# Reciprocal standard deviations by a power of -0.5 on GpSimd, in place of a square root on ScalarE and a reciprocal on VectorE

## The chip, the cores and the metric

The kernel runs on one core of one Trainium2 chip. The metric is the device time in microseconds of one execution. The profiler records one execution; its times count from the first instruction.

## What is computed

An input x of 128 batches (one to a partition), 32 steps and 128 features passes through a conditional mixture of experts. The two reciprocal standard deviations of the text are the two `rsqrt` here: one to a token, one to a batch and feature.

```python
mu = x.mean(-1, keepdims=True); var = x.var(-1, keepdims=True)
h = (x - mu) * jax.lax.rsqrt(var + 1e-05) * ln_g + ln_b
m_t = h.mean(1, keepdims=True); v_t = h.var(1, keepdims=True)
h_norm = (h - m_t) * jax.lax.rsqrt(v_t + 1e-08)
se = subj_emb[subject_ids]
hyp = relu(se @ hyp_w1 + hyp_b1) @ hyp_w2 + hyp_b2
sty = relu(hyp @ sty_w1 + sty_b1) @ sty_w2 + sty_b2
gamma, beta = jnp.split(sty, 2, axis=-1)
h = h_norm * (softplus(gamma) + 1e-08)[:, None, :] + beta[:, None, :]
probs = softmax(h_flat @ router_w)          # 8 experts, the best 2 are used
...
return x + y.reshape(x.shape)
```

## The kernel before, in words

Each engine has a program of its own, written out by hand, and waits on named semaphores; the order of the instructions in each program is the order of the work. `settle` issues an instruction and then waits for its completion.

The layer normalisation works on four chunks of eight steps (LOAD_T = 8). For each chunk VectorE (DVE) waits for the chunk of X, takes statistics (`layer_stats`, L535 to L546, which ends by raising `var_ready`) and one chunk later normalises the first four steps (`layer_norm`, L549 to L556). Between the chunks 1 and 0 stands the copy of the transposed subject embedding (L563). ScalarE (ACT) takes the square root of the variance, eight values to a partition (`layer_sd`, L416, which raises `sd_ready`); DVE makes the reciprocal (L552) and the product of mean and reciprocal (L553, which raises `rsd_ready`); then DVE does four steps of the chunk (L555) and ScalarE the other four (L421). Among these, ScalarE runs the biases and Relu of the small style network (L428, L432, L436).

The instance normalisation follows. The sum over the steps is made by TensorE (PE, L783) for five chunks of four steps and by DVE (L573) for three; DVE centres Z (L579), ScalarE squares it (L450), TensorE (L799) and DVE (L592, L594) sum again. L597 and L598 make the variance, 128x128, and raise `vt_ready`. ScalarE takes its square root (L452, `sdt_ready`), DVE the reciprocal (L600), and L602 to L604 make the coefficients; L604 raises `norm_ready`. Then DVE and GpSimd (POOL) make H from Z: DVE five chunks (L609, L610), GpSimd three (L346, L347). Routing (DVE, with TensorE), the scatter of the tokens by indirect transfers (GpSimd, L352), 71 tiles of 128 rows through the two expert products (TensorE L876 and L885), the return of their rows by indirect transfers (L384) and the output follow.

GpSimd's program before `norm_ready`: constants (L309 to L312), a wait for the index transfer, the indirect gather of the subject embedding (L314), more constants (L316 to L339), and then the wait for `norm_ready`. In the tile `st` the rows are mean 0, variance 1, standard deviation 2, its reciprocal 3; in `co` the variance is 2, the standard deviation 3, its reciprocal 4.

Of the kernel before, what the change touches and what calls it, by code (L numbers as in the profile page):

```python
# [15 lines left out]
B, T, D = 128, 32, 128  # L16
E, FF = 8, 512
SE, SH, S2 = 64, 128, 64
P = 128
# [8 lines left out]
LOAD_T = 8  # L28
# [44 lines left out]
def conditional_moe_kernel(nc, x, ids, ln_g, ln_b, subj_emb, hyp_w1, hyp_b1, hyp_w2, hyp_b2,  # L73
                           sty_w1, sty_b1, sty_w2, sty_b2, router_w, exp_w1, exp_b1, exp_w2, exp_b2, out):
    fp32, i32 = mybir.dt.float32, mybir.dt.int32
    ALU, ACT, AX = mybir.AluOpType, mybir.ActivationFunctionType, mybir.AxisListType

    ctx = ExitStack()
    with ctx:
        def sb(name, shape, dt=fp32):  # L80
            return ctx.enter_context(nc.sbuf_tensor(name, shape, dt))

        def sem(name):
# [36 lines left out]
        stats = sb("stats", [P, T, 6])  # L120
        st = sb("st", [P, 6, T])
        gam = sb("gam", [P, 4, D])
        co = sb("co", [P, 10, D])
        CO_A, CO_C = 8, 9
        mk = sb("mk", [P, TOPK, T * E])
# [61 lines left out]
        var_ready, sd_ready, rsd_ready, z_ready, z_act, mean_ps = (  # L187
            sem(n) for n in ("var_ready", "sd_ready", "rsd_ready", "z_ready", "z_act", "mean_ps"))
        zc_ready, sq_ready, var_ps, vt_ready, sdt_ready = (
            sem(n) for n in ("zc_ready", "sq_ready", "var_ps", "vt_ready", "sdt_ready"))  # L190
# [108 lines left out]
        def _(pool):  # L299
            steps = [0]  # L300

            def settle(ins):

                steps[0] += 1
                ins.then_inc(pool_step, 1)
                pool.wait_ge(pool_step, steps[0])
# [3 lines left out]
            pool.affine_select(out=ident[:, :], in_=ident[:, :], compare_op=ALU.not_equal, fill=1.0,  # L310
                               base=0, pattern=[[-1, P]], channel_multiplier=1).then_inc(ident_ready, 1)
            pool.memset(ones[:, :], 1.0).then_inc(ident_ready, 1)  # L312
            pool.wait_ge(ids_in, 16)
            pool.indirect_dma_start(out=se[:, :], out_offset=None, in_=subj_emb[:, :],  # L314
                                    in_offset=bass.IndirectOffsetOnAxis(ap=idx[:, 0:1], axis=0)).then_inc(se_in, 16)
# [21 lines left out]


            settle(pool.iota(H[:, :, D + 1:D + 2].bitcast(i32), [[1, T], [0, 1]], base=0, channel_multiplier=T))  # L339


            pool.wait_ge(norm_ready, 1)
            for n in range(H_DVE, NCH):
                t = slice(4 * n, 4 * n + 4)
# [59 lines left out]
        @block.scalar  # L404
        def _(act):
            act.dma_start(idx[:, :], ids.rearrange("(b a) -> b a", a=1)).then_inc(ids_in, 16)
            act.dma_start(w_hyp1[:, :], hyp_w1).then_inc(style_in, 16)
            act.dma_start(w_hyp2[:, :], hyp_w2).then_inc(style_in, 16)
            act.dma_start(w_sty1[:, :], sty_w1).then_inc(style_in, 16)
            act.dma_start(w_sty2[:, :], sty_w2).then_inc(style_in, 16)  # L410


            def layer_sd(c):
                t = slice(c * LOAD_T, (c + 1) * LOAD_T)
                act.wait_ge(var_ready, c + 1)
                act.activation(st[:, 2, t], st[:, 1, t], ACT.Sqrt).then_inc(sd_ready, 1)  # L416

            def layer_norm(c):
                act.wait_ge(rsd_ready, c + 1)
                for t in range(c * LOAD_T + LOAD_T // 2, (c + 1) * LOAD_T):  # L420
                    last = act.activation(Z[:, t, :], X[:, t, :], ACT.Identity, scale=st[:, 3, t:t + 1], bias=st[:, 5, t:t + 1])  # L421
                last.then_inc(z_act, 1)


            layer_sd(0)
            act.wait_ge(style_in, 16 * 8)
            act.wait_ge(hyp1_ps, 1)
            act.activation(hyp1T[:, :], pHyp1, ACT.Relu, bias=b_hyp1[:, :]).then_inc(hyp1_sb, 1)  # L428
            layer_sd(1)
            layer_norm(0)  # L430
            act.wait_ge(hyp2_ps, 1)
            act.activation(hyp2T[:, :], pHyp2, ACT.Identity, bias=b_hyp2[:, :]).then_inc(hyp2_sb, 1)  # L432
            layer_sd(2)
            layer_norm(1)
            act.wait_ge(sty1_ps, 1)
            act.activation(sty1T[:, :], pSty1, ACT.Relu, bias=b_sty1[:, :]).then_inc(sty1_sb, 1)  # L436
            layer_sd(3)
            layer_norm(2)
            layer_norm(3)

            act.wait_ge(sty_ps, 1)
            act.activation(gam[:, 0, :], pSty[:, 0:D], ACT.Abs).then_inc(act_step, 1)
            act.wait_ge(act_step, 1)
            act.activation(gam[:, 1, :], gam[:, 0, :], ACT.Exp, scale=-1.0).then_inc(act_step, 1)
            act.wait_ge(act_step, 2)
            act.activation(gam[:, 2, :], gam[:, 1, :], ACT.Ln, bias=1.0).then_inc(gamma_ln, 1)

            for n in range(NCH):
                act.wait_ge(zc_ready, n + 1)
                act.activation(Q[:, 4 * n:4 * n + 4, :], Q[:, 4 * n:4 * n + 4, :], ACT.Square).then_inc(sq_ready, 1)  # L450
            act.wait_ge(vt_ready, 1)
            act.activation(co[:, 3, :], co[:, 2, :], ACT.Sqrt).then_inc(sdt_ready, 1)  # L452


            def turned_out(chunks):
                for n in chunks:
                    act.wait_ge(hT_ps, n + 1)
                    act.activation(Q[:, 4 * n:4 * n + 4, :], pHT[n % 4].rearrange("p (t d) -> p t d", d=P), ACT.Copy).then_inc(hT_sb, 1)  # L458


            def exponentials(g):
                te = slice(T0[g] * E, T0[g + 1] * E)
                t = slice(T0[g], T0[g + 1])
                act.wait_ge(d_ready, g + 1)
                act.activation(rt[:, 1, te], rt[:, 0, te], ACT.Exp)
                act.wait_ge(second_ready, g + 1)
                act.activation(rs[:, 8, t], rs[:, 2, t], ACT.Exp).then_inc(exp_ready, 1)


            act.wait_ge(var_ps, 1)  # L470
            act.wait_ge(vt_ready, 1)
            act.wait_ge(b1_ps, 1)
            act.activation(B1[:, :], pB1, ACT.Copy).then_inc(b1_sb, 1)
            turned_out(range(TURNED_AHEAD))
            exponentials(0)
            turned_out(range(TURNED_AHEAD, NCH))
            exponentials(1)
            act.wait_ge(tiles_ready, GROUPS)
            act.wait_ge(b1_sb, 1)

            def bias_at(i):
                return act.value_load(bias_of[0:1, bass.ds(i, 1)], min_val=0, max_val=(E - 1) * FC)


            ahead = {}

            def step(turn, k):
                i = turn * RING + k  # L490
                if is_tile(i - 1):
                    b = ahead.pop(k - 1, None) if k > 0 else None
                    if b is None:
                        b = bias_at(i - 1)
                    if later(i, 3):
                        act.wait_ge(y_ps, i - 2)
                    for c in range(FC):
                        if c % 2 == 0:
                            act.wait_ge(hid_ps, 2 * i - 1 + c // 2)
                            act.sem_inc(to_bias, 1)  # L500
                        last = act.activation(hid[:, (k - 1) % 2, c, :], pHid[(k - 1) % 2][:, c // 2, c % 2, :], ACT.Relu, bias=B1[:, bass.ds(b + c, 1)])  # L501
                    last.then_inc(hid_sb, 1)
                if is_tile(i) and k < RING - 1:
                    ahead[k] = bias_at(i)
                if is_tile(i - 3):
                    m = (k - 3) % RING
                    act.wait_ge(y_sum, i - 2)
                    act.activation(y[:, m, :], y[:, m, :], ACT.Copy, scale=tile_in[:, m, D:D + 1]).then_inc(y_sb, 1)  # L508

            each_tile(act, NT + 3, step)  # L510

        @block.vector
        def _(dve):
            steps = [0]

            def settle(ins):

                steps[0] += 1
                ins.then_inc(dve_step, 1)
                dve.wait_ge(dve_step, steps[0])  # L520
# [7 lines left out]
            V = nc.vector  # L528
            MEAN, VAR, SD, RSD, TMP, MRSD = range(6)
# [19 lines left out]
            def layer_norm(c):  # L549
                t = slice(c * LOAD_T, (c + 1) * LOAD_T)  # L550
                dve.wait_ge(sd_ready, c + 1)
                settle(V.reciprocal(st[:, RSD, t], st[:, SD, t]))  # L552
                V.scalar_tensor_tensor(st[:, MRSD, t], st[:, MEAN, t], -1.0, st[:, RSD, t], ALU.mult, ALU.mult).then_inc(rsd_ready, 1)  # L553
                for t in range(c * LOAD_T, c * LOAD_T + LOAD_T // 2):
                    last = V.tensor_scalar(Z[:, t, :], X[:, t, :], st[:, MEAN, t:t + 1], st[:, RSD, t:t + 1], ALU.subtract, ALU.mult)  # L555
                last.then_inc(z_ready, 1)  # L556
# [11 lines left out]
            MZ, VZ, VT, SDT, RT, GG, MT, G2 = range(8)  # L568
# [28 lines left out]
            settle(V.scalar_tensor_tensor(co[:, VT, :], co[:, VZ, :], 1.0 / T, co[:, G2, :], ALU.mult, ALU.mult))  # L597
            V.tensor_scalar(co[:, VT, :], co[:, VT, :], EPS_IN, None, ALU.add).then_inc(vt_ready, 1)  # L598
            dve.wait_ge(sdt_ready, 1)
            settle(V.reciprocal(co[:, RT, :], co[:, SDT, :]))  # L600

            V.tensor_tensor(co[:, CO_A, :], co[:, GG, :], co[:, RT, :], ALU.mult)  # L602
            settle(V.tensor_tensor(co[:, CO_C, :], co[:, MT, :], co[:, RT, :], ALU.mult))
            V.tensor_tensor(co[:, CO_C, :], co[:, CO_C, :], pSty[:, D:2 * D], ALU.add).then_inc(norm_ready, 1)  # L604
# [318 lines left out]
```

## Time and profile before

| | |
|---|---|
| median of 3 runs | 272.63 us (272.1 to 272.82) |
| profiled execution, span from the first to the last instruction | 272.0 us |
| busy: PE, PE weight load | 186.6 us (69%), 171.4 us (63%) |
| busy: DVE, ACT, POOL | 169.4 us (62%), 136.1 us (50%), 154.6 us (57%) |
| DMA | 27.93 MB, mean 103 GB/s |

The profile gives no other time for the profiled execution than its span, which lies 0.6 us under the median. Busy time counts the instructions of an engine, not its waits. "The chain that ended last" is followed back from the last instruction: at each step to what released it, or to the instruction before it on its engine. "Issue" is time in which an engine waited for nothing that the profile shows. In a timeline, the brackets behind a row give the idle time of the engine just before it and what ended that.

### The profile page before, as it was taken

The page shows a single profiled execution, that of the slowest core. Times are in us where ns is not written, and L with a number is a line of the kernel's source. Part 1 is how long each engine was busy: PE and PEld are TensorE (multiplying, and loading weights), DVE is VectorE, ACT ScalarE, POOL GpSimd, SP SyncE. Part 2 cuts the span into 40 slices and gives each one's busy share as a digit, 9 for nine tenths or more (in the row PEclk, how much of TensorE's full clock was granted, in tenths as well). Part 3 has the DMA queues.
Part 4 walks back from the last instruction along what each step waited for, and adds up shares of the span by engine and source line. Part 5 has one row for each costly group of instructions (what it writes and reads, how often), then busy time and mean ns, then how long its engine had stood idle before and what let it go on. Part 6 is the DMA issues. An engine that isn't in the chain of part 4 may idle for free.

```text
span 272.0 us, 6162 instructions
## 1 busy us (share of the span) xinstructions
PE 186.6 (69%) x1351; PEld 171.4 (63%) x1351; DVE 169.4 (62%) x528; ACT 136.1 (50%) x409; POOL 154.6 (57%) x186
## 2 busy tenths in 40 slices
PE   0085451869510896799994998978999999993000
PEld 0041221869510895799994997867999999993000
DVE  0698999983496564366672475544767676650383
ACT  1067830231100375387782686555877878783000
POOL 1500007606777777777777777777777775465000
PEclk9998586555555599799996899999999999999555
DMA  5689600000112443432323223232333231110797
GB/s 159 204 267 334 165 0 1 0 2 29 50 49 70 108 100 91 115 93 64 79 58 94 77 69 77 74 73 79 107 98 97 78 98 41 40 35 6 259 365 301
DMA packets 24361, 27.93 MB, mean 103 GB/s; under 512 B 4948, under 2 KB 16503, under 8 KB 24338
## 3 DMA queue, kind: packets, MB, share of 16 engines
q1 hardware_dynamic: 19394, 18.99, 25.0%
q0 software_dynamic: 4352, 8.50, 9.4%
q10 hardware_dynamic: 592, 0.20, 0.3%
q14 instruction: 17, 0.14, 0.2%
q8 instruction: 6, 0.10, 0.2%
HBM read 16.12 MB, written 12.01 MB: 103 GB/s over the span
## 4 chain that ended last, share of the span: by engine, by line
PE 33%; POOL 20%; DVE 19%; DMA 13%; issue 8%; SPq 3%; ACT 2%; ACTq 0%; POOLq 0%; DVEq 0%
PE ps L876 14%; PE ps L885 12%; POOL rows L352 12%; POOL results L384 7%; PE ps L821 3%; DMA Q<-results 3%; DVE H L610 2%; DMA se<-in_L_cond_subj_emb_dram,idx 2%; DVE H L609 2%; DMA idx<-in_itok_B_dram 2%; DMA tile_in<-rows 2%; DMA rows<-H,place 2%; PE ps L868 2%; DVE Q L579 2%; DMA results<-y,tile_in 2%
## 5 line engine op out<-in xcount | busy, mean ns | idle before, releaser
L501 ACT ACTIVATE hid<-ps,B 128x128 f32<-128x128 f32 x284 | 81.9, 368 | 57.7 <-PE ps L876 57.5
L384 POOL DMA_INDIRECT results<-y,tile_in x71 | 73.1, 1030 | 27.9 <-issue 16.8
L352 POOL DMA_INDIRECT rows<-H,place x64 | 64.6, 1009 | 29.3 <-issue 16.5
L876 PE MATMUL ps<-hT,w_tile 128*128 128x128 f32 x568 | 80.1, 287 | 0.0
L885 PE MATMUL ps<-w_tile,hid 128*128 128x128 f32 x568 | 77.1, 280 | 0.1
L876 PEld LDWEIGHTS ps<-hT,w_tile 128*128 128x128 f32 x568 | 73.1, 201 | 1.1 <-issue 0.2
L885 PEld LDWEIGHTS ps<-w_tile,hid 128*128 128x128 f32 x568 | 71.2, 197 | 0.3 <-issue 0.3
L731 DVE COPY w_tile<-W 128x512 f32 x71 | 33.2, 468 | 33.6 <-issue 33.6
L756 DVE TENSOR_TENSOR y<-ps,B 128x128 f32<-128x128 f32 x71 | 20.6, 290 | 20.6 <-PE ps L885 16.4
L508 ACT ACTIVATE y<-y,tile_in 128x128 f32<-128x128 f32 x71 | 28.6, 403 | 5.8 <-issue 1.2
L868 PE MATMUL ps<-ident,tile_in 128*128 128x128 f32 x71 | 20.6, 291 | 15.6 <-DMA tile_in<-rows 15.5
L732 DVE COPY w_tile<-W 128x512 f32 x71 | 30.9, 435 | 0.0
L746 DVE COPY hT<-ps 128x128 f32<-128x128 f32 x71 | 20.3, 286 | 13.5 <-PE ps L868 12.1
L346 POOL TENSOR_TENSOR H<-Z,co 128x512 f32<-128x512 f32 x3 | 5.1, 1710 | 31.8 <-DVE co L604 31.8
L868 PEld LDWEIGHTS ps<-ident,tile_in 128*128 128x128 f32 x71 | 10.5, 148 | 17.9 <-issue 17.1
L815 PE MATMUL ps<-ident,H 128*128 128x128 f32 x32 | 8.8, 430 | 9.4 <-DVE H L610 9.4
L458 ACT ACTIVATE Q<-ps 128x512 f32<-128x512 f32 x8 | 4.8, 595 | 20.4 <-PE ps L815 20.4
L821 PEld LDWEIGHTS ps<-w_router,Q 128*128 128x128 f32 x64 | 14.5, 333 | 0.2 <-issue 0.2
L821 PE MATMUL ps<-w_router,Q 128*128 128x8 f32 x64 | 13.9, 348 | 0.0
L815 PEld LDWEIGHTS ps<-ident,H 128*128 128x128 f32 x32 | 6.7, 246 | 10.3 <-issue 7.1
L766 DVE TENSOR_TENSOR Z<-Z,Q 128x512 f32<-128x512 f32 x8 | 5.5, 688 | 9.2 <-DMA Q<-results 9.2
L799 PE MATMUL ps<-Q,ident 128*128 128x512 f32 x10 | 7.2, 894 | 5.2 <-ACT Q L450 5.2
(161 smaller groups left out, 136.0 us busy)
## 6 DMA issues: line engine op xcount, KB each, us to landing
tile_in<-rows SPq DMA_DIRECT2D x71, 65.0 KB, 1.9
X<-in_x_dram SPq DMA_DIRECT2D x4, 512.0 KB, 7.5
W<-in_L_cond_exp_w_dram SPq DMA_DIRECT2D x1, 2048.0 KB, 9.6
Z<-results SPq DMA_DIRECT2D x8, 256.0 KB, 5.7
Q<-results SPq DMA_DIRECT2D x8, 256.0 KB, 5.9
out_dram<-X SPq DMA_DIRECT2D x8, 256.0 KB, 5.9
results<-y,tile_in POOLq DMA_INDIRECT x71, 2.3
rows<-H,place POOLq DMA_INDIRECT x64, 2.4
```

The source lines that it names most:

```text
L352: pool.indirect_dma_start(out=rows[:, :], out_offset=bass.IndirectOffsetOnAxis(ap=place[:, k, t:t + 1], axis=0), in_=H[:, t, :], in_offset ...
L384: pool.indirect_dma_start(out=results[:, :], out_offset=bass.IndirectOffsetOnAxis(ap=tile_in[:, k, D + 1:D + 2].bitcast(i32), axis=0), in_ ...
L501: last = act.activation(hid[:, (k - 1) % 2, c, :], pHid[(k - 1) % 2][:, c // 2, c % 2, :], ACT.Relu, bias=B1[:, bass.ds(b + c, 1)])
L508: act.activation(y[:, m, :], y[:, m, :], ACT.Copy, scale=tile_in[:, m, D:D + 1]).then_inc(y_sb, 1)
L731: V.tensor_copy(w1_tile[:, k % 4, :], W1[:, bass.ds(w, FF)])
L732: V.tensor_copy(w2_tile[:, k % 4, :], W2[:, bass.ds(w, FC * D)]).then_inc(weights_ready, 1)
L746: V.tensor_copy(hT[:, k % 2, :], pTile[k % 2]).then_inc(tile_sb, 1)
L756: V.tensor_tensor(y[:, m, :], pY[m % 2], B2[:, bass.ds(w // FC, D)], ALU.add).then_inc(y_sum, 1)
L821: last = mm(pLogit[0 if t < T0[1] else 1][:, t * E:(t + 1) * E], Q[:, t, :], w_router[:, :], start=True, stop=True)
L868: nc.tensor.transpose(pTile[k % 2], tile_in[:, k, 0:D], ident[:, :]).then_inc(tile_ps, 1)
L876: last = mm(pHid[k % 2][:, c // 2, c % 2, :], w1_tile[:, k % 4, c * P:(c + 1) * P], hT[:, k % 2, :], start=True, stop=True)
L885: last = mm(pY[k % 2], hid[:, k % 2, c, :], w2_tile[:, k % 4, c * D:(c + 1) * D], start=(c == 0), stop=(c == FC - 1))
```

## The change

A tile `neg_half` of 128x128 is filled with -0.5 on GpSimd. GpSimd raises the variance to that power by one two-operand instruction, once for each of the four chunks (128x8) and once for the 128x128 variance, and raises the semaphores that ScalarE raised. The square roots on ScalarE and the reciprocals on DVE go.

```diff
+        neg_half = sb("neg_half", [P, D])
...
             pool.memset(ones[:, :], 1.0).then_inc(ident_ready, 1)
+            settle(pool.memset(neg_half[:, :], -0.5))
+
+            def layer_rsd(c):
+                t = slice(c * LOAD_T, (c + 1) * LOAD_T)
+                pool.wait_ge(var_ready, c + 1)
+                pool.tensor_tensor(st[:, 3, t], st[:, 1, t], neg_half[:, 0:LOAD_T], ALU.pow).then_inc(sd_ready, 1)
+
             pool.wait_ge(ids_in, 16)
...
             settle(pool.iota(H[:, :, D + 1:D + 2].bitcast(i32), [[1, T], [0, 1]], base=0, channel_multiplier=T))
-
+            for c in range(T // LOAD_T):
+                layer_rsd(c)
+
+
+            pool.wait_ge(vt_ready, 1)
+            pool.tensor_tensor(co[:, 4, :], co[:, 2, :], neg_half[:, :], ALU.pow).then_inc(sdt_ready, 1)
 
             pool.wait_ge(norm_ready, 1)
...
-            def layer_sd(c):
-                t = slice(c * LOAD_T, (c + 1) * LOAD_T)
-                act.wait_ge(var_ready, c + 1)
-                act.activation(st[:, 2, t], st[:, 1, t], ACT.Sqrt).then_inc(sd_ready, 1)
-
...
-            layer_sd(0)
...
-            layer_sd(1)
...
-            layer_sd(2)
...
-            layer_sd(3)
...
-            act.wait_ge(vt_ready, 1)
-            act.activation(co[:, 3, :], co[:, 2, :], ACT.Sqrt).then_inc(sdt_ready, 1)
-
...
                 dve.wait_ge(sd_ready, c + 1)
-                settle(V.reciprocal(st[:, RSD, t], st[:, SD, t]))
...
             dve.wait_ge(sdt_ready, 1)
-            settle(V.reciprocal(co[:, RT, :], co[:, SDT, :]))
-
             V.tensor_tensor(co[:, CO_A, :], co[:, GG, :], co[:, RT, :], ALU.mult)
```

## Rows read from the trace of the kernel before

**Rows 1.** The page, part 4: the chain that ended last, shares of the span by engine.
```profile
PE 33%; POOL 20%; DVE 19%; DMA 13%; issue 8%; SPq 3%; ACT 2%; ACTq 0%; POOLq 0%; DVEq 0%
```

**Rows 2.** The chain in order of time, layer normalisation: start us, length us, what.
```profile
14.07 0.12 DVE st L552
14.20 0.02 issue
...
21.70 0.12 DVE st L552
...
22.05 3.19 ACT Z L421 x8
...
25.27 2.73 DVE co L573
```

**Rows 3.** The chain in order of time, around the 128x128 variance.
```profile
40.05 0.24 DVE co L598
...
40.31 0.32 ACT co L452
...
40.66 0.96 DVE co L600
...
41.64 0.29 DVE co L602
...
42.17 0.30 DVE co L604
...
42.49 0.70 DVE H L609
```

**Rows 4.** Stretches: us, length, busy by engine, granted clock, DMA share, GB/s.
```profile
42.50:55.00 12.50, 7.61 (x35) 6.84 (x35) 12.33 (x11) 2.69 (x4) 9.57 (x6) 0.51 0.00 0
```

**Rows 5.** Timeline of ScalarE: start us, length us, instruction.
```profile
4.17 1.28 ACT L416 ACT_TABLE_LOAD   x1 [4.02 <-issue]
...
34.81 1.28 ACT L452 ACT_TABLE_LOAD   x1
```

**Rows 6.** Timeline of GpSimd.
```profile
7.01 1.15 POOL L314 DMA_INDIRECT se<-in_L_cond_subj_emb_dram,idx  x1 [5.27 <-DMA idx<-in_itok_B_dram]
...
8.95 0.29 POOL L321 TENSOR_SCALAR_AFFINE_SELECT lower<-lower 128x128 f32<-128x128 f32 x1
9.21 0.12 POOL L323 IOTA at_i<- 128x1 int32 x1
...
10.60 0.26 POOL L339 IOTA H<- 128x32 int32 x1
42.61 1.69 POOL L346 TENSOR_TENSOR H<-Z,co 128x512 f32<-128x512 f32 x1 [31.75 <-DVE co L604]
44.38 1.51 POOL L347 TENSOR_TENSOR H<-H,co 128x512 f32<-128x512 f32 x1
...
50.91 1.51 POOL L347 TENSOR_TENSOR H<-H,co 128x512 f32<-128x512 f32 x1
```

**Rows 7.** Timeline of DVE.
```profile
8.99 0.27 DVE L546 TENSOR_TENSOR st<-st 128x8 f32<-128x8 f32 x1
...
13.79 0.28 DVE L563 COPY seT<-ps 64x128 f32<-64x128 f32 x1 [2.06 <-PE ps L775]
...
23.18 0.17 DVE L553 SCALAR_TENSOR_TENSOR st<-st 128x8 f32<-128x8 f32 x1
...
25.27 2.73 DVE L573 TENSOR_REDUCE co<-Z 128x128 f32<-128x1536 f32 x1 [0.69 <-ACT Z L421]
...
49.74 1.64 DVE L610 TENSOR_TENSOR H<-H,co 128x512 f32<-128x512 f32 x1
...
51.30 1.67 DVE L609 TENSOR_TENSOR H<-Z,co 128x512 f32<-128x512 f32 x1
```

**Rows 8.** The tile st: instructions by line, duration ns min/median/max, start of the first and last.
```profile
L546 DVE TENSOR_TENSOR st<-st x4: 166/166/273, 9.0 to 21.5; 128x8 f32<-128x8 f32 x4
...
L552 DVE RECIPROCAL st<-st x4: 185/194/194, 14.0 to 23.0; 128x8 f32<-128x8 f32 x4
```

## The prediction

> **What bounds the kernel now.** I read the page first: the chain that ended last has no engine as its owner, PE holds 33% of it, POOL 20%, DVE 19% [rows 1]. So the kernel is a sequence of stages, and the question is whether the edited instructions lie on that sequence. The chain in order of time answers it. There are two places. From 14.07 us, behind the copy of the transposed subject embedding, DVE is the chain: the reciprocals of L552 stand in it three times (at 14.07, 17.89 and 21.70 us), each 0.12 us and a gap of 0.02 us, and ScalarE's eight normalisations follow up to 25.24 us [rows 2]. The four square roots of L416 are not in the chain. Later, at 40 us, DVE's L598 hands the variance to ScalarE, the square root takes 0.32 us, DVE's reciprocal 0.96 us, and the coefficient of L602 starts at 41.64 us [rows 3]. This second place is wholly serial: no other engine has work for that stretch, and everything behind it (H, routing, the scatter, the expert tiles, the output) takes its data from it. No later transfer starts by a clock of its own, so what is gained or lost here should reach the end one for one. The longer or shorter pause for TensorE costs no speed of its own either: in the stretch that follows the granted clock is 0.51 already, which is its lower level, 1.2 GHz [rows 4].
>
> **What the change removes.** First the table loads. ScalarE's load for the last square root runs at 34.81 us for 1.28 us and is over 4.2 us before the variance is there [rows 5, 3]. The load ahead of the first square root runs at 4.17 us, when nothing waits for ScalarE; the first Relu will want a load in its place. So the loads that go are worth nothing. The four small square roots lie beside DVE's work and are worth nothing as well; their cover is DVE's next block of statistics, four microseconds long. What counts:
> - three reciprocals of L552 with their gaps: 3 x 0.14 = 0.42 us, on the chain [rows 2]. The fourth is beside ScalarE's normalisations.
> - the stretch from the end of L598 (40.05 + 0.23 = 40.28 us) to the start of L602 (41.64 us): 1.36 us, on the chain [rows 3].
>
> So at most 1.78 us goes, and the replacement has to fit into that.
>
> **What it adds.** A fill of neg_half and its wait stand ahead of the gather L314. GpSimd sits idle for 5.27 us there, waiting for the index transfer, so a fill of some 0.2 us is free [rows 6]. Then come four powers of 128x8 and one of 128x128, all behind the last iota (L339, done at 10.86 us) and ahead of the wait for norm_ready, after which GpSimd does its part of H. What is queued behind the last power is only that part, which needs norm_ready anyway. No DMA and nothing on SP's queue moves.
>
> The handovers: GpSimd starts 0.14 us after DVE's L604 ended (42.47 to 42.61 us) [rows 3, 6]; the way back is in no row, and I take 0.08 us, the gap between dependent GpSimd instructions at 44.30 us; together 0.22 us.
>
> **The price of a power** is in no row; everything hangs on it. I call the 128x128 one p and a 128x8 one s.
> - Lower end: a power costs no more than a multiply. GpSimd's 128x512 multiply shows 1.69 us and the add at 50.91 us shows 1.51 us, but DVE's two-operand instructions wait alternately with them: DVE's L609 takes 0.70 us alone [rows 3] and 1.67 us beside the add, ending at 52.97 us [rows 7], 0.55 us after the add ended. So they take turns. The DVE instruction before that one ended at 51.38 us, which leaves 52.42 - 51.38 = 1.04 us for the add itself, 2.0 ns a column. With a fixed part of 0.17 us (the 128x8 instructions of DVE, and about GpSimd's small ones) p = 0.17 + 128 x 2.0 ns = 0.43 us and s = 0.19 us.
> - Upper end: code that spends on every single column what GpSimd's smallest instruction spends on its one column, 0.12 us (the 128x1 iota, L323 [rows 6]): p = 15.4 us, s = 1.0 us.
> - Taken: the two ends are far apart, so I lean on the row nearest in kind, a hard function against an easy one of the same shape. On DVE a reciprocal costs 0.953 us for 128x128 and 0.194 us for 128x8, 6.3 ns a column; a multiply 0.29 and 0.166 us, 1.0 ns a column [rows 3, 8]. That is a factor of 6. A power is a logarithm, a multiply and an exponential; with each of the two functions as dear as a reciprocal that makes 6 + 1 + 6 = 13 multiplies, 13 x 2.0 = 26 ns a column: **p = 0.17 + 3.33 = 3.5 us, s = 0.38 us**. It is an estimate, and the weakest number here.
>
> **Where the small powers end up.** Powers 0 and 1 have cover: DVE has 2.06 us of idle time before the seT copy at 13.79 us [rows 7]; the first starts at about 10.9 us and the second at about 11.9 us. Power 2 is issued when DVE goes on with L553 and L555 of the chunk before; its result is needed four microseconds later. Power 3 likewise, with less room: ScalarE covers DVE by the 0.69 us that DVE waits ahead of L573, and L553 at 23.18 us must be done when ScalarE's second block starts, 22.05 + 1.60 = 23.65 us, which leaves 0.3 us, 0.44 us with the reciprocal gone [rows 7, 2].
>
> Do the engines disturb each other on the way? The rows say yes for two-operand instructions: besides the H stretch, L546 took 0.27 us instead of 0.17 us just once, at 8.99 us, and ended 0.02 us after the affine select that ran from 8.95 to 9.24 us [rows 6, 7, 8]. I therefore charge power 2 in full, s, to DVE, and power 3 with max(0, s - 0.44) = 0. The Trainium skill, SBUF — State Buffer, section "SBUF: two separate sides", speaks against this change in the same sense: VectorE and GpSimd hold one port pair under an exclusive lock for a whole instruction, and the other engine stops fully. By that rule the sum below stands; without it, it would be 0.38 us less. The 0.27 us row agrees with the rule, while no row shows whether L555, with one tensor operand, is stopped too.
>
> **The sum.** Second place: p + 0.22 - 1.36 = 3.5 + 0.22 - 1.36 = +2.36 us. First place: -0.42 + 0.38 = -0.04 us. Together +2.3 us. The profiled execution has a span of 272.0 us, the median of the runs is 272.63 us; the 0.6 us lies outside the span or between runs, and I add to the median: 272.63 + 2.32 = **275.0 us**. The general form is: change = p + s - 1.56 us, and another s - 0.44 us where s is above 0.44 us.
>
> **The rivals.**
> - *A power as cheap as a multiply: faster.* The place is the serial stretch at 40 us; p = 0.43 us replaces 1.14 us, and three reciprocals go: 0.43 + 0.19 - 1.56 = -0.94 us, 271.7 us, and 271.5 us if DVE isn't stopped at power 2. It decides where p + s is below 1.56 us; for a gain beyond 0.3% it must be below 0.74 us. For it: GpSimd's fixed part is small, its one-operand instructions take 0.12 to 0.3 us. Against it: it leaves no room for a function at all. Chance 0.2.
> - *A power of 0.7 to 2.4 us with its small ones: nothing to be measured.* The removed reciprocal and square root are paid for by one instruction about as long: 271.8 to 273.4 us. For it: ScalarE and DVE together need 1.28 us for the same two functions. Against it: they have hardware for them, and GpSimd needs twice DVE's time even for an add (1.04 against 0.6 us). Chance 0.18.
> - *Code that walks the columns: far slower.* With p = 15.4 us and s = 1.0 us both small powers show in the first place too: 15.4 + 1.0 - 1.56 + 0.6 = +15.4 us, 288 us. The case begins at p = 8 us, 280 us. For it: no other arithmetic row of GpSimd has a function in it. Chance 0.16.
> - *The change doesn't do what it says* (the power in another form, more instructions than one): it would show as p again and is shared among these cases.
> - My forecast, p between 2 and 8 us: 273.5 to 280 us, chance 0.46.
>
> **How the numbers follow.** A measurement of this kernel tells about 0.3%, 0.8 us, from no change. Faster 0.2 is the cheap case; same 0.18 the middle one; slower 0.46 + 0.16 = 0.62. Most of the chance lies on one side, but the cheap case is too likely to be left out: the range begins at 271.4 us, its end without a stop of DVE, and reaches into the dear case, to p of about 10 us, 282.5 us; some 6% lies below and 13% above. The predicted time is that of the likeliest case, 275.0 us.
>
> **What would show it.** In the changed profile: the GpSimd row of the 128x128 power, 3.5 us (0.43 in the cheap case, 15 in the dear one), and the time from the end of L598 to the coefficient behind it, 3.7 us in place of 1.36 us; the 128x8 rows, 0.38 us each; ScalarE without the load of 34.8 us and nothing earlier for that; ScalarE's first block of eight normalisations at 22.05 us, moved by less than 0.1 us; DVE's L555 behind power 2 longer by about s. From the coefficient to the end the distance, 230 us, should stay within 0.5 us. The prediction is wrong if p is below 2 us or above 8 us, if the later stages don't carry the shift, or if a power's first use takes longer than the next ones.

## The result and the profile after

The changed kernel takes 292.82 us (median of 4 runs, 292.24 to 294.33) against 272.61 us before; the ratio is 1.0749 with an interval of 1.072 to 1.0778, 19.6 to 21.2 us more. The forecast was 275.0 us with a range up to 282.5 us: the sign was right, the size was not. In every run that has both figures, the time of an execution lies 1.7 to 2.9 us above its span. The profiled execution of before, of 272.0 us, has no time on record, and the other spans of that kernel on record are 268.3 to 271.3 us; so that execution was probably longer than most, and the two profiled spans differ by 18.2 us where the two medians differ by 20.2 us.

The page of the changed kernel, parts 1 and 4: the span, the busy time of each engine, and the chain that ended last by engine.

```profile
span 290.2 us, 6157 instructions
PE 186.1 (64%) x1351; PEld 171.5 (59%) x1351; DVE 167.6 (58%) x523; ACT 132.5 (46%) x402; POOL 182.3 (63%) x192
...
PE 35%; POOL 23%; DVE 20%; DMA 11%; issue 7%; ACT 2%; SPq 1%; ACTq 0%; POOLq 0%; DVEq 0%
```

GpSimd's busy time went from 154.6 to 182.3 us, and its share of the chain from 20% to 23% [rows 1]. Where those 27.7 us lie is shown by GpSimd's groups (line, operation, shapes and count, then busy us and mean ns, then idle time before and its releaser):

```profile
L353 POOL TENSOR_TENSOR co<-co,neg_half 128x128 f32<-128x128 f32 x1 | 20.8, 20779 | 17.0 <-DVE co L598 17.0
L319 POOL TENSOR_TENSOR st<-st,neg_half 128x8 f32<-128x8 f32 x4 | 6.8, 1705 | 4.6 <-DVE st L547 4.5
```

Those are the five powers. The chain in order of time answers to [rows 3]:

```profile
39.47 0.24 DVE co L598
39.70 0.07 issue
39.77 20.79 POOL co L353
60.56 0.02 issue
60.58 0.29 DVE co L600
```

From the end of L598 (39.70 us) to the first coefficient (L600 of the new kernel, 60.58 us) it takes 20.88 us in the place of 1.36 us: 19.52 us more, in one instruction. The handovers are 0.07 and 0.03 us. No other engine has work to speak of in that stretch, and TensorE's granted clock behind it is what it was, 0.50 against 0.51 [rows 4]. It stays the same in the stages that follow, too: in steps of 50 us from the first coefficient on it is 0.50, 0.94, 0.93 and 1.00 after, and 0.51, 0.94, 0.93 and 1.00 before. The stretch of the power and the first 12.5 us behind it (stretches: us, length, busy by engine, granted clock, DMA share, GB/s):

```profile
39.70:60.58 20.88, 0.00 (x0) 0.00 (x0) 0.00 (x0) 0.20 (x1) 20.78 (x1) 0.53 0.00 0
...
60.60:73.10 12.50, 6.79 (x30) 6.01 (x31) 12.29 (x12) 1.84 (x4) 9.64 (x6) 0.50 0.00 0
```

In the layer normalisation, the stretch from the seT copy to L573 is 13.53 to 24.70 us, 11.17 us; before it was 13.79 to 25.27 us, 11.48 us [rows 2, 7]. So the small powers gained 0.31 us there. That is a gain and a loss. Up to DVE's third block of L555 the way is 0.72 us shorter (13.79 to 21.93 us before, 13.53 to 20.95 us after); from there to L573 it is 0.41 us longer, because of one wait. DVE's timeline before:

```profile
21.54 0.17 DVE L546 TENSOR_TENSOR st<-st 128x8 f32<-128x8 f32 x1
21.62 0.19 DVE L552 RECIPROCAL st<-st 128x8 f32<-128x8 f32 x1
21.85 0.17 DVE L553 SCALAR_TENSOR_TENSOR st<-st 128x8 f32<-128x8 f32 x1
21.93 1.11 DVE L555 TENSOR_SCALAR Z<-X,st 128x128 f32<-128x128 f32 x4
```

And after:

```profile
17.31 0.16 DVE L553 SCALAR_TENSOR_TENSOR st<-st 128x8 f32<-128x8 f32 x1
17.38 1.11 DVE L555 TENSOR_SCALAR Z<-X,st 128x128 f32<-128x128 f32 x4
...
20.80 0.17 DVE L547 TENSOR_TENSOR st<-st 128x8 f32<-128x8 f32 x1
20.88 0.16 DVE L553 SCALAR_TENSOR_TENSOR st<-st 128x8 f32<-128x8 f32 x1
20.95 1.11 DVE L555 TENSOR_SCALAR Z<-X,st 128x128 f32<-128x128 f32 x4
22.82 0.17 DVE L553 SCALAR_TENSOR_TENSOR st<-st 128x8 f32<-128x8 f32 x1 [0.76 <-POOL st L319]
```

The gain: from the last instruction of the statistics (L546 before, L547 after) to L553 it was 0.31 us with the reciprocal between them and is 0.08 us without. That is 0.23 us for each of the three, more than the 0.14 us that the chain shows for a reciprocal and its gap [rows 2], because L553 now starts before the instruction ahead of it has ended (20.88 us against 20.80 + 0.17 = 20.97 us).

The loss: the last power (21.04 to 22.79 us) was not ready when DVE was, and DVE sat idle for 0.76 us. The four L555 rows at 17.38 us lie beside the third power (17.47 to 19.22 us) and took 1.11 us, what they take elsewhere: DVE wasn't stopped.

A second small thing on ScalarE (timeline): with no early square root, the first table load waits until the style network's first product is there.

```profile
14.81 1.28 ACT L435 ACT_TABLE_LOAD   x1 [14.65 <-PE ps L776]
16.11 0.37 ACT L435 ACTIVATE hyp1T<-ps,b_hyp 128x128 f32<-128x128 f32 x1
...
21.07 1.65 ACT L429 ACTIVATE Z<-X,st 128x128 f32<-128x128 f32 x4 [1.02 <-DVE st L553]
```

ScalarE still had 1.02 us to spare before its third block, so that load cost nothing.

### The profile page after: what moved, and what is told of

The parts are those of the page before. It is cut to its first block, busy times and chain, and to the rows that moved or that the text cites. A ratio compares the mean times of both kernels' runs of the same rounds, so it can differ in the third digit from the quotient of the medians.

```text
span 290.2 us, 6157 instructions
## 1 busy us (share of the span) xinstructions
PE 186.1 (64%) x1351; PEld 171.5 (59%) x1351; DVE 167.6 (58%) x523; ACT 132.5 (46%) x402; POOL 182.3 (63%) x192
## 4 chain that ended last, share of the span: by engine, by line
PE 35%; POOL 23%; DVE 20%; DMA 11%; issue 7%; ACT 2%; SPq 1%; ACTq 0%; POOLq 0%; DVEq 0%
PE ps L874 15%; PE ps L883 14%; POOL rows L365 10%; POOL co L353 7%; POOL results L397 5%; PE ps L819 3%; DVE H L608 2%; DVE H L607 2%; DMA idx<-in_itok_B_dram 2%; DMA rows<-H,place 2%; PE ps L866 2%; DMA tile_in<-rows 2%; DMA se<-in_L_cond_subj_emb_dram,idx 2%; DVE Q L579 2%; DVE Z L764 2%
## 5 line engine op out<-in xcount | busy, mean ns | idle before, releaser
L729 DVE COPY w_tile<-W 128x512 f32 x71 | 33.3, 470 | 35.0 <-issue 35.0
L730 DVE COPY w_tile<-W 128x512 f32 x71 | 31.5, 444 | 0.0
L353 POOL TENSOR_TENSOR co<-co,neg_half 128x128 f32<-128x128 f32 x1 | 20.8, 20779 | 17.0 <-DVE co L598 17.0
L744 DVE COPY hT<-ps 128x128 f32<-128x128 f32 x71 | 20.3, 285 | 12.5 <-PE ps L866 11.8
L600 DVE TENSOR_TENSOR co<-co 128x128 f32<-128x128 f32 x1 | 0.3, 293 | 20.9 <-POOL co L353 20.9
```

Of the source, the lines that this page charges most:

```text
L353: pool.tensor_tensor(co[:, 4, :], co[:, 2, :], neg_half[:, :], ALU.pow).then_inc(sdt_ready, 1)
L729: V.tensor_copy(w1_tile[:, k % 4, :], W1[:, bass.ds(w, FF)])
L730: V.tensor_copy(w2_tile[:, k % 4, :], W2[:, bass.ds(w, FC * D)]).then_inc(weights_ready, 1)
```

## The experiments

**Each part alone.** First the small powers, with the 128x128 variance as before (against the changed kernel):

```diff
-            pool.wait_ge(vt_ready, 1)
-            pool.tensor_tensor(co[:, 4, :], co[:, 2, :], neg_half[:, :], ALU.pow).then_inc(sdt_ready, 1)
...
+            act.wait_ge(vt_ready, 1)
+            act.activation(co[:, 3, :], co[:, 2, :], ACT.Sqrt).then_inc(sdt_ready, 1)
...
+            settle(V.reciprocal(co[:, RT, :], co[:, SDT, :]))
```

> The four 128x8 powers alone; the 128x128 variance keeps its square root and reciprocal. Theory (a power costs some 0.43 us and 0.16 us a column, and the chain pays only for what no other work covers): each small power 1.7 us, three of them covered, the fourth stops DVE for 0.76 us; three reciprocals of 0.14 us less; the stretch from the seT copy to L573 is shorter by 0.3 us, the span 271.7 us. The 20.2 us of the whole change are 18.2 us of span and 2.0 us outside it: if a power anywhere costs those 2 us, the time is 274.3 us, if not 272.3 us. Rival (the small powers are paid in full, 4 x 1.7 us): 279 us.

Measured: 272.32 us against 272.16 us, ratio 1.0017 (0.9996 to 1.0038): no difference. The rival of small powers paid in full is out. DVE's timeline:

```profile
12.48 0.28 DVE L563 COPY seT<-ps 64x128 f32<-64x128 f32 x1 [2.38 <-PE ps L774]
...
21.68 0.17 DVE L553 SCALAR_TENSOR_TENSOR st<-st 128x8 f32<-128x8 f32 x1 [0.62 <-POOL st L319]
...
23.56 2.73 DVE L573 TENSOR_REDUCE co<-Z 128x128 f32<-128x1536 f32 x1 [0.49 <-ACT Z L427]
```

The stretch from the seT copy to L573 is 11.08 us, 0.40 us less than before. That gain does not show in the time, whose interval runs from -0.1 to +1.0 us; where it went is not shown. No power costs anything outside the span: in these runs the kernel before, too, had times some 2 us above its spans (272.68 us beside 270.2 us, for one). The supposed 2 us came from comparing unlike executions.

Then the large power, with the chunks as before (against the kernel before):

```diff
+            pool.wait_ge(vt_ready, 1)
+            pool.tensor_tensor(co[:, 4, :], co[:, 2, :], neg_half[:, :], ALU.pow).then_inc(sdt_ready, 1)
...
-            act.wait_ge(vt_ready, 1)
-            act.activation(co[:, 3, :], co[:, 2, :], ACT.Sqrt).then_inc(sdt_ready, 1)
...
-            settle(V.reciprocal(co[:, RT, :], co[:, SDT, :]))
```

> The 128x128 power alone; the four chunks keep square root and reciprocal. Theory: the power takes 20.8 us in the place of 1.36 us, DVE waits for it and nothing else happens, +19.5 us: 292.1 us, or 1.3 us less if the later stages give back what they did in the whole change. Rival (a good part of the loss comes from the small powers or from TensorE's clock behind the pause): below 289 us, or the same time with a shorter power.

Measured: 292.37 us, ratio 1.0731 (1.0691 to 1.0771), the loss of the whole change. DVE's timeline, the end of the variance and the first coefficient (L600 and L603 of this kernel):

```profile
38.79 0.23 DVE L600 TENSOR_SCALAR co<-co 128x128 f32<-128x128 f32 x1
60.02 0.29 DVE L603 TENSOR_TENSOR co<-co 128x128 f32<-128x128 f32 x1 [21.00 <-POOL co L343]
```

DVE sat 21.00 us where there had been 1.36 us, +19.6 us; the interval of the time is +18.8 to +21.0 us. So the one instruction is the loss, within that interval.

**Half the columns.** Is it a price by the column, or a fixed one? (Against the kernel before.)

```diff
+            pool.wait_ge(vt_ready, 1)
+            pool.tensor_tensor(co[:, 4, 0:D // 2], co[:, 2, 0:D // 2], neg_half[:, 0:D // 2], ALU.pow).then_inc(sdt_ready, 1)
...
-            act.activation(co[:, 3, :], co[:, 2, :], ACT.Sqrt).then_inc(sdt_ready, 1)
+            act.activation(co[:, 3, D // 2:D], co[:, 2, D // 2:D], ACT.Sqrt).then_inc(sdh_ready, 1)
...
+            dve.wait_ge(sdh_ready, 1)
+            settle(V.reciprocal(co[:, RT, D // 2:D], co[:, SDT, D // 2:D]))
             dve.wait_ge(sdt_ready, 1)
-            settle(V.reciprocal(co[:, RT, :], co[:, SDT, :]))
```

> The 128x128 variance in two halves of columns: 64 by the power on GpSimd, 64 by square root and reciprocal beside it. Theory (price by the column): the power takes 0.43 + 64 x 0.159 = 10.6 us, +9.4 us: 282.0 us. Rival (a fixed price, as a first use or a load of code): the power still takes about 20 us, 292 us.

Measured: 281.70 us, ratio 1.0358 (1.032 to 1.0396), as the theory had it. GpSimd's and DVE's timelines:

```profile
38.99 10.60 POOL L344 TENSOR_TENSOR co<-co,neg_half 128x64 f32<-128x64 f32 x1 [28.95 <-DVE co L603]
```

```profile
39.16 0.55 DVE L605 RECIPROCAL co<-co 128x64 f32<-128x64 f32 x1 [0.32 <-ACT co L457]
49.70 0.29 DVE L608 TENSOR_TENSOR co<-co 128x128 f32<-128x128 f32 x1 [9.98 <-POOL co L344]
```

The half by ScalarE and DVE was done 9.98 us before the half by GpSimd.

**A first use.** One power of one column where GpSimd is idle:

```diff
+            settle(pool.memset(src[:, :], 2.0))
+            settle(pool.tensor_tensor(scr[:, 0:1], src[:, 0:1], neg_half[:, 0:1], ALU.pow))
```

> The kernel before with one power of 128x1 on a scratch tile, at a place where GpSimd is idle for 30 us. Theory: 0.6 us, covered: 272.6 us. If the 2.0 us that the whole change lost outside the span come with the first power in a program: 274.6 us with the span unchanged. Rival (a first power loads something): its row or the gap behind it is longer than 1.7 us.

Measured: 272.29 us, ratio 1.0011 (0.9981 to 1.0041). The row is the first power of its program, and shows neither a load nor a longer start (GpSimd's timeline):

```profile
10.14 0.53 POOL L344 MEMSET src<- 128x512 f32 x1
10.75 0.58 POOL L345 TENSOR_TENSOR scr<-src,neg_half 128x1 f32<-128x1 f32 x1
```

**The price by shape.** Five powers and three multiplies in the same idle stretch, of this pattern:

```diff
+            settle(pool.tensor_tensor(scr[:, 0:32], src[:, 0:32], neg_half[:, 0:32], ALU.pow))
+            settle(pool.tensor_tensor(scr[0:16, 0:32], src[0:16, 0:32], neg_half[0:16, 0:32], ALU.pow))
+            settle(pool.tensor_tensor(scr[0:1, 0:32], src[0:1, 0:32], neg_half[0:1, 0:32], ALU.pow))
```

> Powers on scratch tiles in GpSimd's idle stretch, of 128x1, 128x16, 128x32, 16x32 and 1x32, and multiplies of 128x32, 128x128 and 128x512. Theory (price by the column, all partitions at once): 0.6, 3.0, 5.5, 5.5 and 5.5 us; multiplies 0.2, 0.4 and 1.05 us. Rival (the partitions that one core of the engine holds are worked off one after another): 16x32 as 128x32, but 1x32 far shorter, below 1 us. Rival (all partitions one after another): 16x32 an eighth of 128x32.

The instructions on the scratch tile (durations in ns, minimum, median, maximum of one):

```profile
L345 POOL TENSOR_TENSOR scr<-src,neg_half x1: 578/578/578, 10.7 to 10.7; 128x1 f32<-128x1 f32 x1
L346 POOL TENSOR_TENSOR scr<-src,neg_half x1: 2924/2924/2924, 11.3 to 11.3; 128x16 f32<-128x16 f32 x1
L347 POOL TENSOR_TENSOR scr<-src,neg_half x1: 5427/5427/5427, 14.3 to 14.3; 128x32 f32<-128x32 f32 x1
L348 POOL TENSOR_TENSOR scr<-src,neg_half x1: 5418/5418/5418, 19.8 to 19.8; 16x32 f32<-16x32 f32 x1
L349 POOL TENSOR_TENSOR scr<-src,neg_half x1: 5417/5417/5417, 25.3 to 25.3; 1x32 f32<-1x32 f32 x1
L350 POOL TENSOR_TENSOR scr<-src,neg_half x1: 353/353/353, 30.8 to 30.8; 128x32 f32<-128x32 f32 x1
```

The price is 0.42 us and 0.157 us for each column (5427 - 2924 = 2503 ns for 16 columns), and it is the same for 1, 16 and 128 partitions: the rivals with partitions in a row are out. The multiplies took 0.35, 0.78 and 1.37 us, more than expected; DVE's two-operand instructions of the centring ran beside them (their eight took 6.06 us in the place of 4.91), so these are no clean price.

**Other values.** 2 to the power of 2, 1 to the power of -0.5, 2 to the power of 1, 128x32 each:

```diff
+            settle(pool.tensor_tensor(scr[:, 0:32], src[:, 0:32], src[:, 0:32], ALU.pow))
+            settle(pool.tensor_tensor(scr[:, 0:32], ones[:, 0:32], neg_half[:, 0:32], ALU.pow))
+            settle(pool.tensor_tensor(scr[:, 0:32], src[:, 0:32], ones[:, 0:32], ALU.pow))
```

> Three powers of 128x32 on scratch tiles in GpSimd's idle stretch: 2 to the power of 2, 1 to the power of -0.5, 2 to the power of 1. Theory (one code for all values): 5.5 us each, as in the change. Rival (a price that hangs on the values: whole exponents or a base of 1 are cut short): some of them under half of that.

GpSimd's timeline:

```profile
10.74 5.46 POOL L345 TENSOR_TENSOR scr<-src 128x32 f32<-128x32 f32 x1
16.28 5.44 POOL L346 TENSOR_TENSOR scr<-ones,neg_half 128x32 f32<-128x32 f32 x1
21.80 5.43 POOL L347 TENSOR_TENSOR scr<-src,ones 128x32 f32<-128x32 f32 x1
```

Measured: 5.46, 5.44 and 5.43 us. These values make no difference.

**Does a power stop DVE?** One power, or four multiplies, beside DVE's eight subtractions of 128x512 (L579 before):

```diff
+            pool.wait_ge(zc_ready, 1)
+            settle(pool.tensor_tensor(scr[:, 0:24], src[:, 0:24], neg_half[:, 0:24], ALU.pow))
```

> The kernel before with one power of 128x24 (4.2 us) on a scratch tile, issued when the first centred chunk is there, so that it runs beside DVE's eight two-operand instructions of L579. Theory (a power leaves DVE alone, as L553 and L555 in the changed kernel show, 0.15 and 0.26 us a piece beside the second power): L579 keeps 4.9 us, the time stays. Rival (GpSimd's instruction shuts DVE out from begin to end): a hole of up to 4.2 us in L579 and in the time.

> As the run before, with four multiplies of 128x512 (4 x 1.05 us) in the power's place. Both theories: DVE and GpSimd take turns, as they do when H is made: L579's eight instructions take up to 4.2 us longer, or GpSimd's rows grow to 1.7 us. If nothing of that shows, the turns of H have another cause and the run before tells nothing.

DVE's subtractions, beside the power and then beside the multiplies (durations in ns, minimum, median, maximum):

```profile
L586 DVE TENSOR_TENSOR Q<-Z,co x8: 677/678/725, 27.7 to 31.9; 128x512 f32<-128x512 f32 x8
```

```profile
L589 DVE TENSOR_TENSOR Q<-Z,co x8: 677/1107/1527, 27.6 to 35.2; 128x512 f32<-128x512 f32 x8
```

Beside the power (28.50 to 33.03 us) they keep their 0.68 us, and all eight take 4.94 us; beside the multiplies they take 8.28 us, 3.4 us longer. The power itself took 4.53 us where its columns make 0.42 + 24 x 0.157 = 4.19 us. DVE kept its pace and the power took 0.34 us longer; what held it up is not shown. The single times, 272.51 us and 274.92 us beside 270.69 us for one run of the kernel before, are too few to carry more; the stretches tell it.

**A version with what pays.** Powers for the first three chunks, the fourth chunk and the 128x128 variance as before, and an early square root of a constant that brings the table load back to where it is free (it runs at 3.72 us; against the changed kernel):

```diff
-            for c in range(T // LOAD_T):
+            for c in range(T // LOAD_T - 1):
                 layer_rsd(c)
...
-            pool.wait_ge(vt_ready, 1)
-            pool.tensor_tensor(co[:, 4, :], co[:, 2, :], neg_half[:, :], ALU.pow).then_inc(sdt_ready, 1)
...
+            act.wait_ge(ident_ready, 2)
+            act.activation(early[:, :], ones[:, 0:1], ACT.Sqrt)
...
+            act.wait_ge(sd_ready, 3)
+            act.wait_ge(var_ready, 4)
+            act.activation(st[:, 2, 24:32], st[:, 1, 24:32], ACT.Sqrt).then_inc(sd_ready, 1)
...
+            act.wait_ge(vt_ready, 1)
+            act.activation(co[:, 3, :], co[:, 2, :], ACT.Sqrt).then_inc(sdt_ready, 1)
...
+                if c == T // LOAD_T - 1:
+                    settle(V.reciprocal(st[:, RSD, t], st[:, SD, t]))
...
+            settle(V.reciprocal(co[:, RT, :], co[:, SDT, :]))
```

> The first three small powers alone; the fourth chunk and the 128x128 variance keep square root and reciprocal, and one square root of a constant loads the table early. Theory (a power costs nothing where other work covers it, and leaves DVE alone): the stop of DVE ahead of the last chunk (0.62 us with four small powers) goes, one reciprocal is back off the chain, and the stretch from the seT copy to L573 is 0.4 us shorter than in the kernel before: ratio 0.9985, hard to tell from 1. Rival (the small powers cost something that the chain does not show): ratio above 1.000.

Measured: 271.25 us against 271.92 us, ratio 0.9977 (0.9956 to 0.9997). DVE's timeline, from the copy to the sum (ScalarE's block ends last, as in the kernel before [rows 7]):

```profile
12.42 0.28 DVE L571 COPY seT<-ps 64x128 f32<-64x128 f32 x1 [2.19 <-PE ps L782]
...
23.25 2.73 DVE L581 TENSOR_REDUCE co<-Z 128x128 f32<-128x1536 f32 x1 [0.77 <-ACT Z L430]
```

That is 10.83 us, 0.65 us less than before. The three reciprocals explain it, at the 0.23 us each that their removal gave in the changed kernel too: 0.69 us. It is no spread between profiles, as the stretch takes 11.46 to 11.53 us in the seven experiments that leave DVE's and ScalarE's part of it alone. This version is a little faster than the kernel before, by an interval that only just leaves 1 out; the early square root was not run by itself.

## Why the prediction was wrong, point by point

- **What bounds the kernel**: held. The two places are where the change acts, and the serial stretch passed its loss to the end. From the first coefficient to the end of the span it was 230.36 us before, 229.62 us after, and 229.4 to 231.1 us in the nine experiments, in no order of the power's length. (The 0.74 us between before and after is more than the 0.5 us that was allowed for it.)
- **The price of a power** is the step that failed. It was put at p = 3.5 us and s = 0.38 us, with an upper end of 15.4 and 1.0 us. Measured: 20.78 and 1.71 us, outside the ends as well. The middle value took DVE's ratio of a reciprocal to a multiply over to another engine, and priced two functions by it. But at 0.157 us a column, against my estimate of 2.0 ns a column for an add, a power is nearly 80 adds, not 13. The upper end was no bound at all: that the smallest instruction takes 0.12 us on one column says nothing on what code can spend on a column. The case of code that walks the columns, with a chance of 0.16, had the right shape: a price by the column. Why a column costs that much stays open. The sign needed no more than p + s above 1.56 us by the prediction's own formula, so it does not confirm the estimate.
- **The stop of DVE**: missed the other way. Power 2 was charged with s; the runs show no stop beside a power. Power 3 was put at nothing because s was too small; DVE waited 0.76 us for it, of which 0.41 us reached L573. With the measured p and s the general form gives 20.78 + 1.71 - 1.56 + 1.27 = +22.2 us, 3 us more than the 19.52 - 0.31 = 19.2 us that the stretches add up to. Of that, 1.71 us are the charge on power 2, 0.86 us (1.27 - 0.41) the one on power 3, 0.30 us the reciprocals below, and 0.12 us the handovers. The measured 19.6 to 21.2 us lie 0.4 to 2.0 us above the 19.2 us; single profiles of the later stages differ by 1.7 us, and the remainder is left open.
- **The rule on the port pair**, from the Trainium skill, SBUF — State Buffer, section "SBUF: two separate sides": there a VectorE instruction with two SBUF inputs and a GpSimd instruction that reads SBUF lock each other out for the whole of whichever started first. By that rule the power would put a hole of 4.2 us into DVE's subtractions. The runs show none. Beside GpSimd's multiplies the engines do disturb each other, by 3.4 us over four of them. The measurement decides: with this instruction DVE is not shut out for its length.
- **The removed work**: the 1.36 us held. The three reciprocals were put at 0.42 us, by their shares of the chain; taking them out shortened the way by 0.72 us, 0.69 us of it at the reciprocals themselves. The loads cost nothing. But the remaining first load did not take the old one's place at 4.17 us; it came at 14.81 us, and only ScalarE's spare time hid it.
- **The time outside the span**: I put 0.6 us, outside the span or between runs; it is 1.7 to 2.9 us in the runs that have both figures. That did not enter the sum.

## What to carry to other kernels

When a change hangs on an operation that no row of the profile shows, work out the price at which it breaks even and ask whether anything supports that price; here, at the 128x128 variance, it was about 1.1 us for 128 columns, 9 ns a column, and the operation took 157 ns a column. The ratio between two operations on one engine did not carry over to another engine. And what an instruction is worth on the chain is read from the starts of its neighbours with and without it: a reciprocal's share of the chain was 0.14 us, its removal gave 0.23 us. An expensive instruction on an idle engine can still pay where other work covers it in full: the same operation gains a little in three of the five places and loses 19.5 us in the one where everybody waits.

## What the runs showed that was not expected

GpSimd's power costs 0.42 us and 0.157 us a column, the same for 1 and for 128 partitions (5.42 and 5.43 us for 32 columns) and for all values tried; its first use costs no more than the next. While it runs, DVE's two-operand instructions keep their 0.68 us, though beside GpSimd's multiplies their median rises to 1.11 us.
